# One 512-column bf16 matmul for each pair sum, with the step's last low matmul ahead of it

### What is the reference?

```python
# e: the embeddings of 2048 samples, 39 fields, 16 dimensions, read from 39 tables by ids
def _L0_rec_ref(x_emb, W0, W1):
    x = x_emb
    outs = []
    for W in (W0, W1):
        last = x.shape[1]
        inter = (x[:, :, None, :] * x_emb[:, None, :, :]).reshape(B, last * F, D)
        x = jnp.einsum('bid,hi->bhd', inter, W)      # 128 x (39*39), then 128 x (128*39)
        outs.append(x.sum(axis=-1))
    return jnp.concatenate(outs, axis=-1)
z = _L0_rec_ref(e, L0_rec_W0, L0_rec_W1)
h = jnp.concatenate([z, dense_ctx], axis=1)
h = jnp.maximum(h @ W_top1 + b_top1, 0.0)            # 272 x 512
h = jnp.maximum(h @ W_top2 + b_top2, 0.0)            # 512 x 256
y = h @ W_top3                                       # 256 x 1
```

### What was edited?

The two half matmuls of a pair sum become one matmul over all 512 columns. The low matmul that stood between the halves now runs ahead of that one matmul, behind the step's other low matmuls. The waits, the buffers and the amount that is computed are as they were.

```diff
@@ -483,10 +483,8 @@
                 c, k = divmod(step, KT)
 
                 ge(pe, sq_done, cnt(t, STEPS, step - 1))
-                nc.tensor.matmul(p_sum[step % 2][:, 0:COLS // 2], sel[:, k, :], groups_t(s, c * NT, NT // 2), start=True, stop=True)
                 between()
-                nc.tensor.matmul(p_sum[step % 2][:, COLS // 2:COLS], sel[:, k, :], groups_t(s, c * NT + NT // 2, NT // 2), start=True,
-                                 stop=True).then_inc(sum_mm, 1)
+                nc.tensor.matmul(p_sum[step % 2][:, :], sel[:, k, :], groups_t(s, c * NT, NT), start=True, stop=True).then_inc(sum_mm, 1)
 
             def products(t, step):
 
```

### What did one profiled run look like?

One profiled execution on the slowest core, in us unless ns is written; L12 is line 12 of the kernel. 1 busy time (PEld: TensorE's weight loads), 2 busy tenths in 40 slices (PEclk: granted clock), 3 DMA queues, 4 the chain that ended last, 5 costly groups with the idle time before them and its releaser, 6 DMA issues.

```text
span 838.6 us, 19157 instructions
## 1 busy us (share of the span) xinstructions
PE 779.1 (93%) x6156; PEld 663.8 (79%) x6156; DVE 685.0 (82%) x1143; ACT 607.0 (72%) x1124; POOL 507.6 (61%) x500
## 2 busy tenths in 40 slices
PE   4276879999999999999999999999999999999998
PEld 3175658888888888888979797978888888888876
DVE  6397899898989898988888888888888888888343
ACT  2136678787777878787878787878787878776464
POOL 6777877767776767676767676767676760000000
PEclk9678899999999999999999999999999999999999
DMA  4563112121211111112111111212121211014210
GB/s 110 154 173 88 26 22 35 22 37 22 30 27 29 27 28 27 29 27 30 28 30 28 29 28 24 34 22 35 20 37 20 36 20 25 15 25 129 93 46 1
DMA packets 109757, 34.90 MB, mean 42 GB/s; under 512 B 86193, under 2 KB 106009, under 8 KB 109589
## 3 DMA queue, kind: packets, MB, share of 16 engines
q1 hardware_dynamic: 93852, 30.38, 15.5%
q0 software_dynamic: 15872, 4.09, 6.2%
HBM read 19.42 MB, written 4.76 MB: 29 GB/s over the span
## 4 chain that ended last, share of the span: by engine, by line
PE 68%; DVE 15%; issue 7%; ACT 4%; SPq 3%; DMA 3%; DVEq 1%; ACTq 0%
PE p_x L501 8%; PE p_x L502 8%; PE p_x L503 8%; PE p_z L550 6%; PE p_sum L486 5%; PE p_sum L488 5%; PE p_g L540 4%; PE p_g L541 3%; PE p_g L542 3%; PE p_z L554 3%; DVE sq_lo L1032 3%; DVE g L1041 3%; DVE sq_hi L1022 3%; PE p_xt L525 2%; DVE hot L956 2%
## 5 line engine op out<-in xcount | busy, mean ns | idle before, releaser
L460 POOL DMA_INDIRECT emb<-in_tbl,ids x496 | 507.4, 1023 | 181.9 <-issue 147.2
L749 ACT ACTIVATE sq<-p_sum 128x512 f32<-128x512 f32 (+1 forms) x448 | 272.1, 615 | 32.0 <-PE p_sum L488 30.2
L1032 DVE TENSOR_TENSOR sq_lo<-sq,sq_hi 128x512 fp32r<-128x512 f32 x384 | 263.5, 697 | 37.4 <-ACT sq L749 28.3
L501 PE MATMUL p_x<-sq_hi,v_hi 128*128 128x512 f32 x384 | 181.9, 474 | 4.4 <-DVE sq_lo L1032 4.4
L1022 DVE CAST sq_hi<-sq 128x512 fp32r<-128x512 f32 (+1 forms) x256 | 120.5, 471 | 40.4 <-ACT sq L749 38.1
L748 ACT ACTIVATE sq_hi<-p_sum 128x512 fp32r<-128x512 f32 x192 | 119.1, 620 | 46.9 <-PE p_sum L488 46.8
L503 PE MATMUL p_x<-sq_lo,v_hi 128*128 128x512 f32 x384 | 151.7, 395 | 0.0
L502 PE MATMUL p_x<-sq_hi,v_lo 128*128 128x512 f32 x384 | 151.5, 395 | 0.0
L783 ACT CAST g<-p_g 128x640 fp32r<-128x640 f32 x128 | 90.9, 710 | 55.3 <-PE p_g L542 55.3
L486 PE MATMUL p_sum<-emb_t,sel 117*128 117x256 bf16 x448 | 127.1, 284 | 1.7 <-DVE emb_t L1051 0.9
L554 PE MATMUL p_z<-g,w 128*128 128x128 f32 x624 | 126.4, 261 | 0.0
(11 more groups left out here) (134 smaller groups left out, 1090.0 us busy)
## 6 DMA issues: line engine op xcount, KB each, us to landing
bd<-en SPq DMA_DIRECT2D x512, 19.5 KB
emb<-in_tbl,ids POOLq DMA_INDIRECT x496
ids_h<-ids_dram SPq DMA_DIRECT2D x7, 500.0 KB
r_w<-in_w1t SPq DMA_DIRECT2D x1, 2496.0 KB, 17.5
z_dram<-g SPq DMA_DIRECT2D x32, 64.0 KB, 1.8
small_dram<-found SPq DMA_DIRECT2D x1, 1536.0 KB, 6.5
rows<-small_dram SPq DMA_DIRECT2D x15, 96.0 KB
z_dram<-z_sb SPq DMA_DIRECT2D x16, 64.0 KB, 1.6
```

The lines of the kernel that those rows point to most:

```text
L460: nc.gpsimd.indirect_dma_start(out=emb[s][:, f, :], out_offset=None, in_=tables[f], in_offset=bass.IndirectOffsetOnAxis(ap=ids_sb[s][:, f: ...
L501: nc.tensor.matmul(p_x1[:, :], v_hi[:, k, :], sq_hi[slot][:, :], start=(k == 0), stop=False)
L749: nc.scalar.activation(sq[slot][0:rows, :], p_sum[step % 2][0:rows, :], ACT.Square).then_inc(sq_done, 1)
L1032: nc.vector.tensor_tensor(sq_lo[slot][:, :], sq[slot][:, :], sq_hi[slot][:, :], ALU.subtract).then_inc(lo_done, 1)
```

### How fast was the old version?

| what | value |
|---|---|
| time, median of 3 runs | 839.43 us |
| the profiled execution's own time | 840.38 us |
| its span, first to last instruction | 838.6 us |
| TensorE matmuls, busy | 779.1 us (93% of the span) |
| TensorE weight loads, busy (beside the matmuls) | 663.8 us (79%) |
| VectorE, ScalarE, busy | 685.0 us (82%), 607.0 us (72%) |
| from 400 to 520 us: matmuls, VectorE, ScalarE busy in 120 us | 117.97, 104.02, 95.28 us |
| from 400 to 520 us: granted TensorE clock, share of full | 1.00 |
| from 200 to 760 us: TensorE's waits on other engines, listed | 8.5 us, 13 times, on line 1014 of VectorE |

### What was expected?

TensorE was taken as the bound: +5.4 us from 270 steps, less 1 to 2 us over 178 sums, made about +4 us; with part lost in VectorE's wait, +3.1 us, 842.5 us, range 839.6 to 845.5 us.

### What happened to the run time?

Slower: a run takes 0.74% more time than it did.

The kernel takes 845.65 us, the median of 4 runs (844.9 to 846.66), against 839.6 us before (4 runs): a ratio of 1.0074 with a 95% interval of 1.0056 to 1.0092. It is slower by 6.05 us. The profiled execution took 844.9 us, its span is 843.1 us.

What follows compares the result with a forecast made beforehand.

Steps and rivals of the forecast that it cites:

- TensorE sets the pace: From 400 to 520 us TensorE's matmuls are busy 117.97 of 120 us, so its stream's change sets the time's.
- the load of the second low's weights: Of two low matmuls in a row, the second costs about 0.11 us, as 128 columns can't hide its load.
- Each of 270 steps loses 0.02 us: Second-layer steps, first half sum to second product: from 0.546 us to 0.57 us, 270 times, +5.4 us.
- The 178 sums that have no low with them: Steps without the second layer: sum and first product at best 0.01 us shorter, returning 1 to 2 us in all.
- the wait for VectorE that recurs in each tile: Once a tile, VectorE is late anyway, so part of the loss may vanish: from about +4 to +3.1 us.
- The strongest way to the other side: Second low's load at most 0.06 us, 448 sums each save 0.01 us or more: about 835 us; over 0.2% faster: 0.09.

### Why the prediction missed the size

The main cause of the outcome: in 270 steps the last of the second layer's low matmuls (128 columns, 32-bit weights) has lost its place between the two half sums. Two halves gave a step two places at which the bf16 weights of `sel`, the pair sum's 0/1 matrix, are loaded, and each of its last two lows stood ahead of one of them. With one sum there is one such place for two lows. A low takes about 0.06 us where a load of bf16 weights follows, and about 0.11 us where a load of 32-bit weights follows; the reading that fits all runs is that 128 columns are over before that load is done.

Between the halves the last low cost about 0.08 us: from the first half sum to the second product it was 547 ns with it and 465 ns without it. Behind another low it costs 0.11 us: two lows take 173 ns up to the sum, one takes 62. The difference, less 2 or 3 ns that the merged sum returns, is the 27 ns by which a plain step grew. Why it was 0.08 and not 0.06 us between the halves, no run tells.

Changing the order alone, with the halves kept, brought the time to 848.11 us beside 839.1 us before; using the whole sum alone, where no low is due, left it at 839.64 us.

The prediction point by point:

- TensorE sets the pace, and the loss comes from the load of the second low's weights. Right: the loss comes with the low's new place, and the load is the reading that fits all runs. Only the premise that a half sum ahead of the low hides its load whole was too strong, as the low cost 0.08 us there and not 0.06. A kernel in which the first low has 256 instead of 128 columns needs only 6 ns more for the pair; moving the low behind the sum moves the price to the first product (634 ns from the first low to the second product, against 636 in the changed kernel and 609 before) and leaves the time at 843.55 us.
- Each of 270 steps loses 0.02 us, in all 5.4 us, because the stretch from the first half sum to the second product grows from 0.546 to 0.57 us. This is the step that failed. The two figures differ by 0.024 us, 6.5 us over 270 steps, and the rounding took 1.1 us off; the rest of the miss lies for the most part in the steps at a chunk's start. The 240 plain steps lose 27 ns each (636 less 609, means of the 178 with two fields and all three products), 6.5 us. The 30 steps at a chunk's start lose 79 ns each (640 less 561), 2.4 us: there the low now comes behind four matmuls of 40 columns and no longer behind a half sum of 256, and the forecast had counted these steps like the others. With the low behind the merged sum this stretch fell from 640 to 590 ns. The two terms make 8.9 us instead of 5.4.
- The 178 sums that have no low with them return 1 to 2 us. They return about 5 ns each (465 less 460), 0.9 us.
- A part vanishes in the wait for VectorE that recurs in each tile. Right in kind: the pause ahead of the embedding transposes falls by 0.215 us a tile, 3.2 us over 15 tiles. It was put at about 1 us.

The sum by these sizes is 8.9 - 0.9 - 3.2 = 4.8 us. The period of a tile grew by 0.402 us in the trace (43.180 to 43.582, means of ten inner tiles), 6.0 us over 15 tiles, close to the measured 6.05 us; the two profiled executions lie only 4.5 us apart, as the start-up ahead of the first tile was 1.9 us shorter in the one after. Of the 1.2 us between 4.8 and 6.0, 0.6 us show as a longer way from the second to the third product (231 instead of 228 ns in the second layer's steps, 0.04 us a tile over all products); why it is longer, no run tells, and the rest is not assigned. So the forecast of 842.5 us had the side and the mechanism, but half the size, and 845.65 us lies just above its range of 839.6 to 845.5. That it came so close is partly luck: the loss of the steps was put 3.5 us too low, and what the wait gives back 2.2 us too low.

The strongest way to the other side was that two lows in a row are slow for another reason than the load. The kernel with the low behind the sum, where they are apart and a step still takes 634 ns, speaks against it: being next to each other is not what costs.

The Trainium skill, "TensorE: Matmul & The Clock Gate", section "LDWEIGHTS (loading the stationary operand)", puts a load at its columns divided by 1.2, in ns; for 128 columns that is an estimate of 107 ns. The trace agrees: behind a low of 128 columns the next matmul with 32-bit weights starts about 0.11 us later, not 0.06. The record of such a load is longer, 188 ns, so it is the distance between starts that agrees. The same page, section "Weight-path perf modes — Fast Weight Load (FWL) and DoubleRow", says that a faster load is used for 128 weights that are not FP32. The records after the change agree in kind: a load for `sel` takes 98 ns on the page of the profile, one for a low 188 ns.

### What carries over to other kernels?

Read a stream of matmuls as pairs: the columns of one against the weight load of the next. In this kernel a low of 128 columns took 0.06 us ahead of bf16 weights and 0.11 us ahead of 32-bit ones, so a bf16 matmul between short 32-bit ones did work of its own, and merging two of them, with the low moved out of their middle, cost more than it saved. Before such a merge, count the places of the other kind, by step, and price the odd steps (here the start of a chunk) by their own rows. When a wait shrinks, ask for each of the two engines whether it came earlier or later.

### What did the runs show that was not expected?

- Columns can be free: 128 more columns in front of a 32-bit weight load cost 6 ns instead of some 56, the price of the same columns where bf16 weights follow.
- One cast on VectorE moves a tile's wait. With the first lows at 256 columns a tile's period was 43.41 us in the trace, against 43.58 in the changed kernel, though the stretches of the second layer were 4 ns longer a step: a cast ahead of `resid` took 0.42 instead of 0.63 us. In the times (843.2 and 845.65 us, ratios to before of 1.0055 and 1.0074) the two intervals overlap.
- VectorE's stretch from `resid` to the split of `en` was 6.62 us before and with the halves kept around the low, and 6.37 us in all kernels in which the low had moved, with the same instructions. The difference is one cast of a square, the first behind `resid` (0.63 us in the median tile before, 0.42 us after), and 0.05 us in the subtraction behind it. Where the low had moved and the first lows kept their 128 columns, the cast ahead of `resid` was the long one instead. So VectorE's whole way from the cast ahead of `resid` was about as long before as after, 7.79 and 7.81 us. No run here tells what stretches these casts.
